# A language-model tower on one core: residual gathers placed behind the masks of step 5, the last sum in two steps, and a two-buffer second residual

**Profile.** How to read it: one execution, slowest core, us unless ns; L and a number is a source line. 1 busy time by engine, 2 the same in 40 slices (tenths; PEclk the granted TensorE clock), 3 DMA queues, 4 the chain that set the end, 5 groups by cost and what they waited for, 6 DMA issues and landing times. The chain is left out here.

```text
span 3052.6 us, 90439 instructions
## 1 busy us (share of the span) xinstructions
PE 2912.2 (95%) x37582; PEld 1873.7 (61%) x37582; DVE 2325.7 (76%) x3949; ACT 1816.6 (60%) x3340; POOL 1945.0 (64%) x2105
## 2 busy tenths in 40 slices
PE   3999999999999999999999999999999999999985
PEld 1566666666666666666666666666666666666652
DVE  2677877778878778877778778777877777777774
ACT  2456656666656666656666655666655666655654
POOL 2666666666666666666666666666666666666661
PEclk8999999999999999999999999999999999999997
DMA  2022122222122222122221122222212222222212
GB/s 86 9 47 52 33 54 50 50 50 50 36 50 50 50 50 50 38 49 50 50 50 50 36 50 50 52 48 50 42 45 50 57 45 48 43 43 50 50 43 49
DMA packets 315992, 145.68 MB, mean 48 GB/s; under 512 B 283841, under 2 KB 302530, under 8 KB 315586
## 3 DMA queue, kind: packets, MB, share of 16 engines
q1 hardware_dynamic: 303298, 106.34, 16.3%
q0 software_dynamic: 12288, 33.57, 3.8%
HBM read 39.20 MB, written 16.78 MB: 18 GB/s over the span
## 5 line engine op out<-in xcount | busy, mean ns | idle before, releaser
L391 POOL TENSOR_TENSOR e_lo<-e_f,e_hi 128x1024 f16<-128x1024 f32 x256 | 545.4, 2130 | 22.0
L559 ACT ACTIVATE e_f<-scores 128x1024 f32<-128x1024 f32 x256 | 262.9, 1027 | 283.8 <-PE scores L843 269.9
L490 ACT ACTIVATE q_hi<-ring,bias_qk 128x512 f16<-128x512 f32 x256 | 176.1, 688 | 387.8 <-PE ring L727 387.8
L727 PE MATMUL ring<-xT_hi,w_hi 128*128 128x512 f16 x1024 | 389.6, 380 | 4.1 <-DVE k_lo L615 1.6
L727 PE MATMUL ring<-xT_lo,w_hi 128*128 128x512 f16 x1024 | 389.6, 380 | 0.0
L727 PE MATMUL ring<-xT_hi,w_lo 128*128 128x512 f16 x1024 | 389.6, 380 | 0.0
L377 POOL TENSOR_SCALAR_AFFINE_SELECT e_f<-e_f 128x1024 f32<-128x1024 f32 x256 | 282.0, 1102 | 159.3 <-ACT e_f L559 158.7
L615 DVE SCALAR_TENSOR_TENSOR q_lo<-ring,bias_qk,q_hi 128x512 f16<-128x512 f32 x256 | 191.9, 750 | 160.9 <-ACT q_hi L490 158.6
L708 DVE TENSOR_REDUCE neg_max<-scores 128x8 bf16<-128x1024 f32 x256 | 312.5, 1221 | 2.6 <-PE scores L871 1.9
L671 DVE TENSOR_REDUCE sum<-f 128x8 f32<-128x1024 f32 x256 | 309.5, 1209 | 4.8 <-ACT f L524 4.8
L693 DVE TENSOR_REDUCE neg_max<-scores 128x8 bf16<-128x1024 f32 x256 | 310.8, 1214 | 0.5 <-PE scores L835 0.5
(11 more groups left out here) (149 smaller groups left out, 8560.7 us busy)
## 6 DMA issues: line engine op xcount, KB each, us to landing
h<-h SPq DMA_DIRECT2D x32, 512.0 KB, 3.5
out_dram<-y SPq DMA_DIRECT2D x32, 512.0 KB, 2.8
rows<-in_L_tok_weight_dram,idx POOLq DMA_INDIRECT x128
res<-in_L_tok_weight_dram,idx POOLq DMA_INDIRECT x128, 2.8
qk2T<-qk SPq DMA_TRANSPOSE x128, 4.3
q_hi<-in_L_attn_Wq_dram SPq DMA_DIRECT2D x1, 1024.0 KB
q_lo<-in_L_attn_Wk_dram SPq DMA_DIRECT2D x1, 1024.0 KB
k_hi<-in_L_attn_Wv_dram SPq DMA_DIRECT2D x1, 1024.0 KB
```

The source lines that it names most:

```text
L391: nc.gpsimd.tensor_tensor(e_lo[:, w % 2].rearrange("p b c n -> p (b c n)"), e_f[:, w % 2].rearrange("p b c n -> p (b c n)"), e_hi[:, w % 2 ...
L490: nc.scalar.activation(hi[:, n], b, ACT.Identity, bias=bias_qk[:, w, n:n + 1]).then_inc(high[kind], 1)
L559: nc.scalar.activation(e_f[:, w % 2].rearrange("p b c n -> p b (c n)"), AB[:], ACT.Exp, scale=SCALE1).then_inc(e_exp, 1)
L727: ins = MM(dst, x, w, start=n == 0, stop=n == 3 * len(a) - 1, skip_group_check=True)
```

**Old kernel.**

| what | value |
|---|---|
| median of 3 executions | 3055.16 us (3054.36 to 3055.97) |
| the profiled execution's own time | 3054.31 us |
| its span in the profile | 3052.6 us |
| TensorE (PE) busy | 2912.2 us, 95% |
| VectorE (DVE) busy | 2325.7 us, 76% |
| GpSimd (POOL) busy | 1945.0 us, 64% |
| ScalarE (ACT) busy | 1816.6 us, 60% |
| mean granted TensorE clock | 0.99 of full speed |
| bytes moved by DMA | 145.68 MB |

**Task.**

```python
h = table[token_ids]                                   # 128 x 128 x 256
h = h + attn1(layernorm(h))                            # 16 heads of 64, biases
h = h + attn2(layernorm(h))                            # 16 heads of 16, no mask

# attn1: q, k, v = x @ Wq + bq, x @ Wk + bk, x @ Wv + bv
#        scores = q k^T / 8, masked where (j > i) | (j < i - 64), softmax, @ v, @ Wo + bo
# attn2: scores = q k^T / 16, softmax, @ v, then
#        z = l2norm(z @ Wo); z = l2norm(z @ Wff); z = gelu(z)
```

**Modification.** Five things move together:

- The four gathers of `res1` are issued by GpSimd in step 5, behind that step's masks, and no longer in step 4, ahead of the masks of step 5.
- The additions of `c_all` to `res1` are done in steps 6, 7, 1 and 2 (the last two in the next iteration), before in 5, 6, 7 and 0, and stand ahead of the second normalisation's work in a step.
- The last sum is taken in two parts: the first sequence in step 5, the other three in step 7. The store of `y` moves from step 5 to step 7.
- `h2` has two buffers, used by groups in turn. The copy of `h2` to `h3` and its semaphore are gone.
- VectorE, before it writes `h2` of the first and second sequence, waits for the sum of the group that had this buffer two groups before.

```diff
--- before.py
+++ after.py
@@ -47,7 +47,7 @@
           "s2": [10 + v for v in range(W)],
           "pv": [w + 1 for w in range(W) for _ in range(2)],
           "o": [w + 1 for w in range(W)],
-          "res1": [5 + t for t in range(T)],
+          "res1": [6, 7, 9, 10],
           "wo": [6 + 2 * t for t in range(T)],
           "x2T": [8 + 2 * t for t in range(T)],
           "qk2": [9 + 2 * t for t in range(T)],
@@ -136,8 +136,7 @@
         rows = sb("rows", [P, T, D], F32)
         xn = sb("xn", [P, T, D], F32)
         res1 = sb("res1", [P, T, D], F32)
-        h2 = sb("h2", [P, T, D], F32)
-        h3 = sb("h3", [P, T, D], F32)
+        h2 = sb("h2", [P, 2, T, D], F32)
         x2 = sb("x2", [P, 2, D], F32)
         st6 = sb("st6", [P, 2, T, 6], F32)
         mv = sb("mv", [P, 2, T, 2], F32)
@@ -260,7 +259,6 @@
         ss_ok = sem("ss_ok")
         nrm = sem("nrm")
         gelu_ok = sem("gelu_ok")
-        h3_in = sem("h3_in")
         out_sum = sem("out_sum")
         stored = sem("stored")
 
@@ -318,17 +316,10 @@
                         sp.sem_inc(sp_past, 1)
                         sp.dma_start_transpose(qk2T[:, t % 2].rearrange("p w h n -> p (w h) n"),
                                                qk2[:, 0:2 * H * HALF]).then_inc(qk2_in[t % 2], 16)
-                    if s == 5 and 2 in live:
-                        ge(sp, out_sum, count(it, 1, 2, 1))
+                    if s == 7 and 2 in live:
+                        ge(sp, out_sum, count(it, 2, 2, 2))
                         sp.sem_inc(sp_past, 1)
                         sp.dma_start(out_q[:, bass.ds(it * T - 2 * T, T), :], y[:]).then_inc(stored, 16)
-                    if s == 5 and 1 in live:
-
-                        sp.wait_ge(done["wo"], count(it, T, 1, T))
-                        sp.sem_inc(sp_past, 1)
-                        ge(sp, out_sum, count(it, 1, 1, 0))
-                        sp.sem_inc(sp_past, 1)
-                        sp.dma_start(h3[:], h2[:]).then_inc(h3_in, 16)
 
             iterations(nc.sync, iteration)
             sp.wait_ge(stored, 16 * NG)
@@ -409,6 +400,9 @@
                             sh = nc.gpsimd.tensor_scalar(shift[:, 0, t:t + 1], mv[:, 0, t, 0:1], rstd[:, 0, t:t + 1],
                                                          -1.0, ALU.mult, ALU.mult)
                         sh.then_inc(ln1_sh, 1)
+                    for d, t in at("res1", s, live):
+                        pool.wait_ge(gathered2, count(it, 16 * T, d, 16 * T))
+                        nc.gpsimd.tensor_tensor(res1[:, t], res1[:, t], c_all[:], ALU.add).then_inc(res1_ok, 1)
                     for d, t in at("wo", s, live):
                         pool.wait_ge(ln2_eps, count(it, T, d, t + 1))
                         nc.gpsimd.tensor_tensor(rstd[:, 1, t:t + 1], rstd[:, 1, t:t + 1], pow_half[:, 0:1],
@@ -435,7 +429,7 @@
                         pool.wait_ge(nrm, count(it, 7, 2, 6))
                         ge(pool, gelu_ok, count(it, 1, 2, 0))
                         nc.gpsimd.tensor_tensor(inv[:, 2], inv[:, 0], inv[:, 1], ALU.mult).then_inc(nrm, 1)
-                    if s == 4 and 0 in live:
+                    if s == 5 and 0 in live:
                         pool.wait_ge(idx2_in, count(it, 16, 0, 16))
                         ge(pool, done["wo"], count(it, T, 0, 0))
                         pool.sem_inc(pool_past, 1)
@@ -443,14 +437,13 @@
                             nc.gpsimd.indirect_dma_start(
                                 out=res1[:, t, :], out_offset=None, in_=table[:, :],
                                 in_offset=bass.IndirectOffsetOnAxis(ap=idx2[:, t:t + 1], axis=0)).then_inc(gathered2, 16)
-                    if s == 5 and 2 in live:
+                    if s in (5, 7) and 2 in live:
+
+                        some = slice(0, 1) if s == 5 else slice(1, T)
                         pool.wait_ge(gelu_ok, count(it, 1, 2, 1))
-                        pool.wait_ge(h3_in, count(it, 16, 2, 16))
+                        pool.wait_ge(ln2_st, count(it, T, 2, T))
                         pool.sem_inc(pool_past, 1)
-                        nc.gpsimd.tensor_tensor(y[:], y[:], h3[:], ALU.add).then_inc(out_sum, 1)
-                    for d, t in at("res1", s, live):
-                        pool.wait_ge(gathered2, count(it, 16 * T, d, 16 * T))
-                        nc.gpsimd.tensor_tensor(res1[:, t], res1[:, t], c_all[:], ALU.add).then_inc(res1_ok, 1)
+                        nc.gpsimd.tensor_tensor(y[:, some], y[:, some], h2[:, it % 2, some], ALU.add).then_inc(out_sum, 1)
 
             pool.wait_ge(w_bias, 5)
             iterations(nc.gpsimd, iteration)
@@ -541,7 +534,7 @@
                     for d, t in before(s, live, "wo"):
                         act.wait_ge(ln2_sh, count(it, T, d, t + 1))
                         ge(act, made["x2T"], count(it, T, d, t - 1))
-                        nc.scalar.activation(x2[:, t % 2], h2[:, t], ACT.Identity, scale=rstd[:, 1, t:t + 1],
+                        nc.scalar.activation(x2[:, t % 2], h2[:, (it - d) % 2, t], ACT.Identity, scale=rstd[:, 1, t:t + 1],
                                              bias=shift[:, 1, t:t + 1]).then_inc(x2_ok, 1)
                     if s == 2 and -1 in live:
                         normed(it, -1, 0)
@@ -638,14 +631,15 @@
                                             ALU.mult).then_inc(done[kind], 2)
                 elif kind == "wo":
                     dve.wait_ge(res1_ok, count(it, T, d, n + 1))
-                    if n == 0:
-                        ge(dve, h3_in, count(it, 16, d, 0))
+                    if n < 2:
+
+                        ge(dve, out_sum, count(it, 2, d + 2, n + 1))
                     ge(dve, x2_ok, count(it, T, d, n - T + 1))
                     ge(dve, ln2_sh, count(it, T, d, n - T + 1))
-                    nc.vector.scalar_tensor_tensor(out=h2[:, n], in0=b[:, 0:D], scalar=UNSCALE, in1=res1[:, n],
+                    nc.vector.scalar_tensor_tensor(out=h2[:, (it - d) % 2, n], in0=b[:, 0:D], scalar=UNSCALE, in1=res1[:, n],
                                                    op0=ALU.mult, op1=ALU.add).then_inc(done[kind], 1)
                     dve.wait_ge(done[kind], count(it, T, d, n + 1))
-                    nc.vector.bn_stats(st6[:, 1, n], h2[:, n]).then_inc(ln2_st, 1)
+                    nc.vector.bn_stats(st6[:, 1, n], h2[:, (it - d) % 2, n]).then_inc(ln2_st, 1)
                     dve.wait_ge(ln2_st, count(it, T, d, n + 1))
                     dve.sem_inc(dve_past, 1)
                     nc.vector.bn_aggr(mv[:, 1, n], st6[:, 1, n]).then_inc(ln2_mv, 1)
```

**Outcome.** New time over old: 0.9879, so faster.

| what | before | after |
|---|---|---|
| median | 3055.51 us | 3018.32 us (3018.16 to 3019.6) |
| the profiled execution | 3054.31 us | 3018.16 us |
| its span | 3052.6 us | 3016.4 us |
| TensorE busy | 2912.2 us, 95% | 2905.2 us, 96% |
| bytes moved by DMA | 145.68 MB | 128.91 MB |

The ratio is 0.9879 with a 95% interval of 0.9864 to 0.9894: 1.2% faster. (The median of before is taken here with the execution that ran beside the changed kernel.) Lines of the changed kernel are numbered anew: 727 is now 721 (`product`), 443 is 437 (gathers of `res1`), 377 and 391 are 368 and 382 (masks, `e_lo`), 559 is 552.

What follows compares the result with a forecast made beforehand. The prediction took TensorE, busy 95% of the span, to bound the kernel. Removing 32 waits of about 1.0 us gave 3055.2 - 32 = 3023 us, with a range of 3017 to 3042 us.

Steps and rivals of the forecast that it cites:

- The main cause: In step 5, the res1 gathers ahead of the masks make TensorE wait; moving them behind the masks removes about 32 us.
- That the wait named "issue" was GpSimd's: Step 5, first v_hi and e_hi product: 1.14 us idle until GpSimd's e_lo subtraction ends; 32.6 us in 33 waits.
- That a gather holds GpSimd: Before step 5's masks: four res1 gathers (4.9 us) held GpSimd from 1565.21; the masks began only at 1570.11.
- That `e_lo` would be some 3.8 us early: Step 5: with masks starting at about 1565.2, e_lo is ready near 1571, about 3.8 us before TensorE wants it.
- That the additions at steps 1 and 2 and the late store cost nothing: Step 1's added res1 addition (0.72 us) leaves step 2's e_lo some 2 us ahead; later idx load has similar slack.
- That step 6 would be served no later than before: Step 6: gathers and a quarter of the last sum end near 1576.5, so it is served no later than before.
- That `res1` would be ready about 3 us before VectorE wants it: After the moved gathers: res1 of the first sequence is ready about 3 us before VectorE wants it.
- The sum: Whole kernel: 3055.2 us less 32 us for the removed waits gives 3023 us.
- The term for the waits: TensorE's once-per-iteration wait in step 5 goes: 32 iterations x about 1.0 us = 32 us.
- The part of the change that looked idle: Last sum: a quarter (0.6 us) stays in step 5; moving the rest to step 7 takes nothing from TensorE.

**Why the prediction was right, and where its sum was short.**

**The main cause.** TensorE bounds the kernel, and in each iteration it stood still once for about 0.9 us, because GpSimd issued four gathers (4.9 us) ahead of the masks that the next product needed. With the gathers behind the masks this wait is gone: 32.6 us in 33 waits became 1.0 us in one, the distance between TensorE's products around it went from 11.81 to 10.78 us, an ordinary iteration went from 91.04 to 90.13 us, and the kernel from 3055.5 to 3018.3 us. With this move alone, made in the kernel before, it took 3022.1 us; with everything else of the change but this move it took 3057.4 us.

**That the wait named "issue" was GpSimd's.** The prediction read this from two times that fell together, the end of the `e_lo` subtraction and the start of the product 0.1 us later, and not from the name that the view gives. It held. The Trainium skill, "Perfetto Trace Analysis", on the optimization strategy, would have one find the gaps between slices on the most-contended engine and what blocks it there. In this trace the gap had no releaser in the view, and only the times of the other engines told it.

**That a gather holds GpSimd.** Each of them takes 0.95 to 1.12 us of the engine and 0.30 us to the next. The Trainium skill, "Perfetto Trace Analysis", on the DMA instruction issued by GpSimd, says that the interval in the profile ends when the last descriptor is written and not when the data has moved. The trace agrees in this: the instructions last 0.95 to 1.12 us, and in the kernel before the data landed 2.8 us (median) after an issue.

**That `e_lo` would be some 3.8 us early.** It is 4.0 us early. With only one of the four gathers moved behind the masks the gain was 33.2 us, of 37.2 us with all four, and 0.34 us were left between the end of `e_lo` and its use. The whole lateness was less than the 1.25 us of one gather.

**That the additions at steps 1 and 2 and the late store cost nothing.** Right for GpSimd, which is what the prediction looked at: after the change `e_lo` of step 2 ends at 1519.28 and the first product is at 1521.48, 2.2 us later (the prediction estimated 2 us), and the gathers at the start of an iteration do not wait for the indices that are now loaded behind the store. For TensorE it was not nothing. The prediction named the addition at step 1; the one in step 2 was not in it, and it runs at the same time as VectorE's two instructions for `v2n`; these take 0.81 us where they took 0.49, and TensorE's product of `v2n` starts 0.10 us later in each iteration, about 3 us in the whole kernel (an estimate, 32 x 0.10). The same 0.10 us were lost with the gathers put back ahead of the masks, where an ordinary iteration took 91.12 us instead of 91.04. That the addition slows VectorE is read from times that coincide, in every kernel that has it there; it was not tried alone.

**That step 6 would be served no later than before.** Right: its masks start 11.3 us after the end of the exponential of step 5, before it was 13.7 us.

**That `res1` would be ready about 3 us before VectorE wants it.** Mis-sized: the addition ends at 1563.35 and VectorE starts on it at 1565.27, so 1.9 us. It cost nothing in an ordinary iteration. In the draining iterations of the kernel with only the gathers moved there was no such reserve: VectorE waited 4.0 us for this addition.

**The sum.** It was 32 us, and the measured gain is 37.2 us. The term for the waits was right as the view counts them: 32.6 - 1.0 = 31.6 us. What it left out, in the two profiled executions with spans 36.2 us apart:

- 1.7 us of half clock. Twice in the kernel before there are 2.06 us instead of 0.30 between two gathers, and TensorE waited 2.6 us; after one of the two its granted clock was 0.50 for a while. The wait was in the sum, the slower products behind it were not. With the gathers put back it was the other of the two, and it cost 94.56 - 92.89 = 1.7 us again.
- about 1.3 us before the first iteration: the first normalisation's power comes at 53.01 us before and at 51.76 us after. Three further kernels, each with a part of the change, have it at 52.41 to 52.67 us, so this is more likely scatter between executions than an effect; it was not tested.
- the remaining 1.6 us fit what two small terms leave of each other. TensorE gained 1.03 us at the place of the wait, where the view lists 0.86 us as idle, and lost the 0.10 us at `v2n`: 0.07 us more than the listed wait, or about 2 us in 27 iterations (an estimate).

**The part of the change that looked idle.** The prediction gave the split of the last sum no value. With the gathers moved but the sum whole (2.36 us, in step 5) the kernel took 3022.1 us, 3.7 us more than with the whole change. Ordinary iterations are equal at 90.13 us. The loss is in the draining iterations, where TensorE's steps are shorter, so that the longer work of GpSimd in step 5 makes both the masks of step 6 and the addition to `res1` behind them late. TensorE waits 1.40 us for `e_lo`, then 0.76 and 2.91 us for VectorE, which itself waited 4.0 us for that addition, and some 6 us of half clock follow. With the whole change TensorE waits 1.35 and 1.82 us in the same stretch, for VectorE, and keeps the clock. Of the 4.3 us between the two profiled spans 3.2 us lie in the draining iterations. That the cause is the sum was read from the traces, where the late masks begin as the sum ends; it was not tried alone. It is seen only behind the moved gathers: with the gathers ahead of the masks and the sum split, these iterations took no less than in the kernel before (246.0 and 245.1 us). The missing copy of 16.8 MB was not tried by itself; ordinary iterations are equal, 90.13 us, with it and the whole sum and without both, so no gain of it is seen there.

**What to carry to other kernels.**

When the bounding engine waits for "issue" at a fixed place, look on the other engines for the instruction whose end meets its start, and ask what that engine did just before it. Work that nobody needs soon, such as issuing gathers, belongs behind the work that the bounding engine needs next, and even one instruction moved can be enough, since only what exceeds the slack costs. Draining iterations had less slack than ordinary ones here: a piece of work that is free in the steady state can cost a few us there. And look at what runs on the other engines at the place where moved work lands: an instruction that makes nobody wait can still make a neighbour slower.

**What the runs showed of the hardware.**

- In the kernel before, the gap between the first and the second gather of `res1` was 2.06 us instead of 0.30 us in two iterations, fourteen apart. The same two iterations are the long ones in all three kernels that issue gathers ahead of the masks (the kernel before, four gathers put back, three put back). In the changed kernel the gap there is 0.54 us. Why it is longer was not tested.
- Four waits of TensorE of 2.58 to 2.61 us were seen at this place, two in the kernel before and two with the gathers put back. After two of them the granted clock fell (to 0.50 in one, to 0.60 and 0.55 in stretches of 2 us in the other), and after two it stayed at 1.00.
- Thirteen executions of the kernel before, made beside the experiments, fall into three groups: two with a mean granted clock of 0.991 took 3051.7 and 3051.9 us, four with 0.990 took 3053.4 to 3054.8 us, and seven with 0.988 took 3055.3 to 3056.8 us. The groups are about as far apart as the 1.7 us that one stretch of half clock cost; that the number of such stretches makes them was not looked at in a trace.
- VectorE's two `v2n` instructions (128x128, float32) take 0.49 us in ordinary iterations where no addition or subtraction of GpSimd runs at the same time, before and after the change. Beside the addition of `c_all` to `res1` they take 0.81 to 0.83 us in most iterations, and once, beside GpSimd's `e_lo`, 2.50 us. The reason was not tested.
